# A perceiver block on one core: a pair's context products 16 slots behind its scores instead of 15

## The diff under test

In slot i of pair m's scores, TensorE had multiplied the probabilities of pair m - 2 with ctx at step t = i + 1, and at i = 7 had begun with step 0 of pair m - 1. It now does step t = i of pair m - 2 in every slot. u's high part, its low part, the product with wprime and the two additions stand one slot later each. The buffers and the waits stay as they were.

```diff
# TensorE
-                    p, t = (m - 1, 0) if i == 7 else (m - 2, i + 1)
+                    p, t = m - 2, i
...
-                    if i == 2 and live(m - 3):
+                    if i == 3 and live(m - 3):
                         p = m - 3
                         pe.wait_ge(wprime_lo, min(p + 1, G))
                         pe.wait_ge(u_lo_ready, p + 1)
# ScalarE
-                    if i == 7 and live(m - 2):
-                        p = m - 2
+                    if i == 0 and live(m - 3):
+                        p = m - 3
                         act.wait_ge(u_ready, p + 1)
# VectorE
-                    if i in (3, 4) and live(m - 3):
-                        add_head(m - 3, i - 3)
+                    if i in (4, 5) and live(m - 3):
+                        add_head(m - 3, i - 4)
...
-                    if i == 0 and live(m - 3):
+                    if i == 1 and live(m - 3):
                         p = m - 3
                         dve.wait_ge(u_hi_ready, p + 1)
```

## The program it belongs to

```
q = (layernorm(x) @ Wq) as 16 heads of 128;  k, v = ctx @ Wk, ctx @ Wv as 8 heads, each used by two q heads
attn = softmax(q k^T / sqrt(128), masked)     # 128 tokens x 2048 keys, for each head and row
x = x + (attn @ v, heads side by side) @ Wo
x = x + self_attention(layernorm(x));  x = x + experts(layernorm(x))
```

## Baseline

| what | before |
|---|---|
| median of 3 runs (lowest, highest) | 309.2 us (308.32, 310.17) |
| profiled execution: its time, its span | 310.22 us, 308.5 us |
| granted TensorE clock | 0.999 |
| PE (TensorE) busy | 288.8 us, 94% |
| DVE (VectorE) busy | 231.0 us, 75% |
| ACT (ScalarE) busy | 220.3 us, 71% |
| POOL (GpSimd) busy | 180.9 us, 59% |
| DMA queue q1 | 51.20 MB, 80.6% of 16 engines' span |

### One profiled run, no edit

How to read it: one execution, slowest core, us unless ns; L and a number is a source line. 1 busy time by engine, 2 the same in 40 slices (tenths; PEclk the granted TensorE clock), 3 DMA queues, 4 the chain that set the end, 5 groups by cost and what they waited for, 6 DMA issues and landing times.

```text
span 308.5 us, 6008 instructions
## 1 busy us (share of the span) xinstructions
PE 288.8 (94%) x1938; PEld 219.9 (71%) x1938; DVE 231.0 (75%) x718; ACT 220.3 (71%) x415; POOL 180.9 (59%) x192
## 2 busy tenths in 40 slices
PE   7899999999999998979989979898999987899996
PEld 7587767777877775657656747575779866778894
DVE  4456997778899987757696796896587448886676
ACT  1716799987979899796887859799886225755642
POOL 3642677877889998595997869566775113000000
PEclk9999999999999999999999999999999999999999
DMA  6999869989999999999999997976999991000000
GB/s 220 404 419 341 155 124 149 180 164 141 170 152 180 191 171 194 174 197 189 174 205 170 210 185 140 195 134 116 167 168 186 273 380 59 2 2 2 0 17 18
DMA packets 144175, 51.84 MB, mean 168 GB/s; under 512 B 136584, under 2 KB 140176, under 8 KB 143376
## 3 DMA queue, kind: packets, MB, share of 16 engines
q1 hardware_dynamic: 143856, 51.20, 80.6%
q10 hardware_dynamic: 288, 0.26, 0.3%
HBM read 17.63 MB, written 0.26 MB: 58 GB/s over the span
## 4 chain that ended last, share of the span: by engine, by line
PE 61%; DVE 10%; ACT 10%; issue 6%; POOL 6%; DMA 5%; SPq 1%; DVEq 0%; ACTq 0%; POOLq 0%
PE ps L1190 7%; PE ps L1162 7%; PE ps L871 6%; PE ps L1192 6%; PE ps L1191 6%; PE ps L1164 6%; PE ps L1163 6%; POOL p L1043 4%; DVE scores L1474 3%; PE ps L1115 3%; PE ps L891 3%; DMA pT<-p 2%; DMA ctxT_s<-in_ctx_turned_dram 2%; ACT p L1273 2%; ACT scores L1266 2%
## 5 line engine op out<-in xcount | busy, mean ns | idle before, releaser
L1043 POOL TENSOR_TENSOR p<-scores,p 128x512 f16<-128x512 f32 x128 | 149.6, 1193 | 50.2 <-ACT p L1273 49.6
L1474 DVE CUSTOM_DVE_ANT_0 scores<-ps,mask_bias,row_max 128x512 f32<-128x512 f32 x96 | 71.8, 748 | 32.2 <-PE ps L1164 31.2
L1190 PE MATMUL ps<-pT,ctx_hi 128*128 128x256 f16 x256 | 70.2, 274 | 4.1 <-DMA pT<-p 4.1
L1192 PE MATMUL ps<-pT,ctx_lo 128*128 128x256 f16 x256 | 69.8, 273 | 0.0
L1191 PE MATMUL ps<-pT,ctx_hi 128*128 128x256 f16 x256 | 69.8, 273 | 0.0
L1273 ACT ACTIVATE p<-scores 128x1024 f16<-128x1024 f32 x64 | 67.7, 1057 | 1.8
L1162 PE MATMUL ps<-ctxT_hi,qs_hi 128*128 128x512 f32 (+1 forms) x128 | 56.7, 443 | 4.6 <-DVE row_max L1474 3.3
L1266 ACT ACTIVATE scores<-scores,neg_max,q_scale 128x1024 f32<-128x1024 f32 x32 | 39.6, 1238 | 16.3 <-DVE neg_max L1481 16.1
L1164 PE MATMUL ps<-ctxT_hi,qs_lo 128*128 128x512 f32 (+1 forms) x128 | 49.6, 387 | 0.0
L1163 PE MATMUL ps<-ctxT_lo,qs_hi 128*128 128x512 f32 (+1 forms) x128 | 49.4, 386 | 0.0
L1190 PEld LDWEIGHTS ps<-pT,ctx_hi 128*128 128x128 f16 x256 | 25.1, 98 | 25.8 <-issue 16.5
(11 more groups left out here) (188 smaller groups left out, 510.6 us busy)
## 6 DMA issues: line engine op xcount, KB each, us to landing
wq_s<-in_L_xattn_Wq_dram SPq DMA_DIRECT2D x4, 512.0 KB, 9.5
ctxT_s<-in_ctx_turned_dram SPq DMA_DIRECT2D x2, 1024.0 KB, 10.7
ctx_s<-in_ctx_dram SPq DMA_DIRECT2D x2, 1024.0 KB, 12.7
wo_s<-in_L_xattn_Wo_dram SPq DMA_DIRECT2D x2, 1024.0 KB, 15.4
pT<-p SPq DMA_TRANSPOSE x128, 3.3
gu_b<-_L_ffn_gate_up_proj_dram SPq DMA_DIRECT2D x4, 512.0 KB, 7.6
down_b__123<-in_L_ffn_down_proj_dram SPq DMA_DIRECT2D x6, 256.0 KB, 8.6
gu_a<-_L_ffn_gate_up_proj_dram SPq DMA_DIRECT2D x4, 256.0 KB, 3.1
```

The costliest lines, as they stand in the source:

```text
L1043: last = pool.tensor_tensor(p16[:, q, 1, keys], scores[:, q // 2, q % 2 * QUARTER:(q % 2 + 1) * QUARTER][:, keys], p16[:, q, 0, keys], ALU ...
L1190: pe.matmul(u_bank, ch, hi, start=(kb == 0), stop=False)
L1192: mm = pe.matmul(u_bank, cl, hi, start=False, stop=(kb == KB - 1))
L1474: dve.tensor_tensor_reduce(scores[:, h, keys], bank(i % 2), mask_bias[:, b, keys], 1.0, row_max[:, par, i - 1:i] if i % 4 else -MASKED[b], ...
```

## A guess before measuring

TensorE, busy in 94% of the span, was taken to bound the kernel where the change acts; 309.2 - 3.8 (waits for turned probabilities) + 1.0 (gain lost again elsewhere) = 306.4 us, range 304.6 to 309.2 us.

## On the chip

Run time went up by 0.95%.

The changed kernel takes 312.42 us (median of 6 runs, 311.57 to 314.19) against 309.56 us of the kernel before on the same chip: a ratio of 1.0095, 95% interval 1.0063 to 1.0126. It is slower by some 2.9 us.

A forecast was written before the change was run, and what follows sets the result against it.

The forecast's parts named there:

- the followers were taken to be free: u's high part, low part, product with wprime and addition move by the same slot, so distances between them stay; no cost counted.
- The wait for turned probabilities: TensorE's three waits for transposed probabilities, 4.1 us, were to shrink to some 0.3 us, gaining 3.8 us at most.
- The gain that comes back on VectorE: Part of the gain reappears at VectorE's score evictions or in row 0's self-attention steps; 1 us taken off.
- The tail: Products carried past the last score are work TensorE had to do anyway, so neutral; no time added.
- The rival that was named: Transpose queue waits 1.3 us in most pairs for buffers freed a slot later; about 310.5 us, no chance of its own.

## Looking back

### Why the prediction was wrong

The prediction was 306.4 us with a range of 304.6 to 309.2 us, faster; the kernel takes 312.4 us and is slower by 0.95% (0.63 to 1.26%).

**The main cause is the move of the followers (u's high part, its low part, its product with wprime and the two additions), not the products' later start.** With the products alone a slot later the kernel took 308.7 us (ratio 0.9972, 0.9949 to 0.9996); with only u's parts, its product with wprime and the additions a slot later it took 314.6 us (ratio 1.0149, 1.0112 to 1.0186). In that second kernel TensorE waited 7.1 us for VectorE's evictions of scores (each frees the bank that a later slot's scores go to), exactly as in the changed kernel, against 3.3 us before.

**The step that failed: the followers were taken to be free, because the distances between them stay.** The distances to each other stay, but each follower also has neighbours in its new slot. On VectorE, which works through one list in order, u's low part came behind the scaling of q and ahead of the low part of the transposed ctx. In pair 6 (counted from 0) that step then met a subtraction of GpSimd and took 1.73 us instead of 0.99, so an eviction came 0.63 us later and TensorE waited 1.0 us. The second addition came ahead of the low part of q and the self-attention steps of row 0, and the low part of q (a VectorE step that prepares a coming pair's scores) then took 1.06 us in the median instead of 0.42. Both halves of the move matter: with u's two parts put back in the changed kernel it took 310.9 us (ratio to the kernel before 1.0043, 1.0019 to 1.0068), with the product with wprime and the additions put back 311.1 us (1.0057, 1.003 to 1.0083, which isn't separated from the changed kernel's 1.0063 to 1.0126; here the waits say more than the time). In the latter TensorE's eviction wait fell to 3.2 us, and 3.6 us of waiting for u's low part came in its place, since that put the product too close behind it. A single place was not shown to be it: the second addition alone moved in the kernel before gave 310.4 us, within its uncertainty of no change, though TensorE's waits for transfers, still 4.1 us there, can hide a late eviction. With the low part of q put ahead of that addition in the changed kernel, it took 311.5 us, not separated from 312.4 us.

**The wait for turned probabilities: right for the changed kernel, too high for its worth.** It was to fall from 4.1 to about 0.3 us, and fell to 0.5 us. But the products' own part of this is smaller: with them alone moved it was still 2.0 us, and the kernel gained 1.0 us where 2.8 us had been forecast. With the followers alone moved, the wait also fell to 1.9 us, probably because TensorE, held up at the evictions, came later to it: so in the changed kernel a part of the missing wait may only have changed its name.

**The gain that comes back on VectorE: right in kind, mis-sized.** One microsecond was set aside for waits that would reappear at the evictions or in row 0's self-attention. The listed eviction wait grew by 3.8 us (3.3 to 7.1 us), which by itself undoes the 3.6 us won on the transfers.

**What the waits cost in full.** The list counts idle time behind the end of a product, and that end is modelled: a product of u stands in the trace as 0.27 us, while the next one starts 0.11 us after it when nothing holds it. So each wait costs up to 0.16 us more than listed, and short ones are not listed at all. Counted from start to start, as the excess over the same sequence of products unheld and only where it is above 0.15 us, evictions held TensorE for 4.6 us (6 times) before and for 10.7 us (17 times) in the changed kernel; each of these holds ended 0.06 to 0.16 us after an eviction did. The transfers held it for 4.6 and 0.7 us. With 0.4 us more at u's low part that is 6.1 - 3.9 + 0.4 = 2.6 us, against the 2.9 us measured.

**The tail was not quite neutral.** From the last pair's first eviction to the end of the last product with wprime the kernel before took 31.1 us and the changed one 32.4 us. With the products alone a slot later it was 31.8 us; six products at 0.11 us are 0.66 us, work carried past the last score that earlier slots no longer hold, as the prediction had it. Of the rest, 0.4 us is a wait: the last pair's u waits at its low part, which now stands behind the step that adds the cross-attention to x, and TensorE waited 0.7 us there instead of 0.3, in every run with u's low part in its new slot. Behind that product, with the followers alone moved, the rest of the span took 61.1 us instead of 60.4, with no dip of the clock; why was not followed further.

**The rival that was named did not happen.** The queue of transposes was to wait for its buffers and bring the time to 310.5 us. Its longest issue is 2.38 us against 2.46 before, and the wait for what it delivers fell.

Except for the second addition, no run moved VectorE's steps without ScalarE's (u's high part goes with its low part) or TensorE's (the product with wprime goes with the additions). That VectorE alone carries the loss rests on the waits and timelines, not on a run of its own.

### What to carry to other kernels

A step that is moved by a slot keeps its distance from its own chain and gets new neighbours on its engine: look up, slot by slot, what else stands there, above all on an engine whose evictions release TensorE. When a shift is meant to give slack to one transfer, shift only the consumer of that transfer first, and let the steps behind it stay as long as they have room; here that made the difference between 308.7 and 312.4 us. And two steps that are moved together can spoil each other when only one is put back.

### What the runs showed of the hardware

**An operation of VectorE with both inputs in SBUF is held while GpSimd subtracts.** The low part of q took 0.42 us when it started just ahead of GpSimd's subtraction, and 1.29 us when it started 0.15 us behind the start of one that lasted some 1.2 us. Over its eight executions the median went from 0.42 us to 1.06 us. The low part of the transposed ctx in pair 6 (two inputs in SBUF too) took 0.99 us when it met the last 0.44 us of a subtraction and 1.73 us when it started 0.01 us behind the start of one. Operations with one input from PSUM kept their time through the same stage (changed kernel, ns min/median/max):

```profile
L1419 DVE TENSOR_TENSOR qs_lo<-qp,qs_hi x8: 410/1059/1390, 119.2 to 212.1; 128x256 f16<-128x256 f32 x8
L1373 DVE TENSOR_TENSOR ctx_lo<-ps,ctx_hi x8: 676/689/692, 28.3 to 125.0; 128x512 f16<-128x512 f32 x8
L1529 DVE SCALAR_TENSOR_TENSOR u_lo<-ps,ctx_down,u_hi x16: 471/478/484, 61.5 to 248.4; 128x256 fp32r<-128x256 f32 x16
```

The Trainium skill, on the page "SBUF — State Buffer", section "Who interferes with whom", says that a VectorE instruction with two SBUF inputs contends with a GpSimd instruction that reads SBUF, that what they contend for is an exclusive lock, and that the order of issue decides who blocks. The trace agrees: the held low part of q ends 0.28 us behind the end of the subtraction that started ahead of it (155.36 against 155.08 us). What the runs add is that the longer operation need not cost anything: with the second addition alone moved in the kernel before, the low part of q rose to 0.99 us in the median and TensorE's eviction wait stayed at 3.3 us.

**TensorE's clock dips in the tail in some executions.** In the profiled execution of the changed kernel the granted clock was 0.60 between 262 and 266 us, so most of that stretch lay at 1.2 GHz instead of 2.4 (columns: us, PE busy us and count, clock, DMA share, GB/s):

```profile
258.00:262.00 4.00, 2.62 (x23) 1.00 0.00 0
262.00:266.00 4.00, 3.53 (x22) 0.60 0.01 2
```

TensorE had stood idle for 1.4 of the 4 us ahead of it. The kernel before had 2.31 us busy in the same window and kept its clock in the execution shown here. In 7 of 25 other executions of it the mean clock was 0.993 or 0.994 as well, and these took 309.8 to 311.2 us, against a median of 309.7 of all 25. So the dip is not tied to the change. From the last product with wprime to the end of the span, the kernel before took 60.7 us without the dip, and with u's parts put back in the changed kernel 62.4 us with it; with the followers alone moved it was 61.4 us without, and in the changed kernel 62.8 us with it. By these pairs, which hold the place of u's low part equal, a dip costs an estimated 1.4 to 1.7 us.
